# Layer-0 preparation reordered: queries and keys of all tiles first, first head stacked in halves, output buffer not cleared

**Profiler page.** One profiled execution on the slowest core, in us unless ns is written; L12 is line 12 of the kernel. 1 busy time (PEld: TensorE's weight loads), 2 busy tenths in 40 slices (PEclk: granted clock), 3 DMA queues, 4 the chain that ended last, 5 costly groups with the idle time before them and its releaser, 6 DMA issues.

```text
span 812.5 us, 16101 instructions
## 1 busy us (share of the span) xinstructions
PE 730.2 (90%) x4856; PEld 607.5 (75%) x4856; DVE 586.4 (72%) x1050; ACT 549.2 (68%) x1114; POOL 431.9 (53%) x469
## 2 busy tenths in 40 slices
PE   2926999999789999999889599999999999999898
PEld 1614666666658899988678488888888888889687
DVE  5497788788659877883689677777777777767663
ACT  4445999999335666643536788888888888872450
POOL 5154666666243343420469647777677767745310
PEclk9966999999989999999999899999999999999999
DMA  4055663231069000000000000000000000003001
GB/s 142 1 237 203 181 196 64 52 66 38 1 190 238 1 0 0 0 1 1 1 0 1 1 14 14 15 26 13 13 13 26 13 13 13 26 15 117 1 1 52
DMA packets 41736, 40.68 MB, mean 50 GB/s; under 512 B 33312, under 2 KB 36128, under 8 KB 41248
## 3 DMA queue, kind: packets, MB, share of 16 engines
q1 hardware_dynamic: 41696, 40.18, 16.8%
HBM read 23.33 MB, written 9.50 MB: 40 GB/s over the span
## 4 chain that ended last, share of the span: by engine, by line
PE 70%; DVE 12%; ACT 10%; issue 4%; POOL 2%; DMA 1%; ACTq 0%; DVEq 0%; SPq 0%; POOLq 0%
PE PS L153 9%; PE PS L846 8%; PE PS L154 8%; PE PS L155 8%; PE PS L826 5%; PE PS L863 5%; PE PS L821 4%; PE PS L862 4%; PE PS L822 4%; ACT AT L362 4%; ACT AH L361 2%; PE PS L311 2%; PE PS L572 2%; PE PS L312 2%; DVE AL L387 2%
## 5 line engine op out<-in xcount | busy, mean ns | idle before, releaser
L1052 DVE TENSOR_TENSOR PTL<-PS,PTH 128x512 fp32r<-128x512 f32 (+1 forms) x160 | 101.4, 637 | 52.6 <-ACT PTH L975 52.1
L1040 DVE TENSOR_REDUCE NM<-PS 128x1 f32<-128x1024 f32 (+7 forms) x128 | 96.3, 753 | 25.4 <-PE PS L826 25.4
L975 ACT CAST PTH<-PS 128x512 fp32r<-128x512 f32 (+1 forms) x160 | 86.6, 543 | 30.6 <-PE PS L846 27.5
L968 ACT ACTIVATE PB<-PS,NM 128x1024 f32<-128x1024 f32 (+7 forms) x128 | 95.3, 746 | 10.1 <-DVE NM L1040 9.7
L362 ACT ACTIVATE AT<-PS 128x512 f32<-128x512 f32 (+1 forms) x160 | 86.2, 592 | 12.7 <-PE PS L274 12.7
L846 PE MATMUL PS<-IDF,PB 128*128 128x128 f32 x576 | 88.1, 276 | 1.3 <-DVE PTL L1052 1.2
L821 PE MATMUL PS<-KH,QH 128*128 128x512 f32 (+1 forms) x192 | 75.4, 393 | 8.1 <-DVE KL L1764 6.9
L862 PE MATMUL PS<-PTH,KVS 128*128 128x256 f32 x320 | 78.8, 282 | 0.0
L826 PE MATMUL PS<-KH,QL 128*128 128x512 f32 (+1 forms) x192 | 75.9, 396 | 0.0
L863 PE MATMUL PS<-PTL,KVS 128*128 128x256 f32 x320 | 75.7, 281 | 0.0
L846 PEld LDWEIGHTS PS<-IDF,PB 128*128 128x128 f32 x576 | 64.8, 140 | 7.6 <-issue 5.6
(11 more groups left out here) (298 smaller groups left out, 2155.1 us busy)
## 6 DMA issues: line engine op xcount, KB each, us to landing
l_stacks<-SLT SPq DMA_DIRECT2D x16, 512.0 KB, 3.8
LB<-l_rows SPq DMA_DIRECT2D x16, 256.0 KB, 3.4
WO<-in_wo SPq DMA_DIRECT2D x1, 3072.0 KB, 28.2
UP<-in_up SPq DMA_DIRECT2D x4, 640.0 KB, 5.0
DOWN<-in_down SPq DMA_DIRECT2D x4, 640.0 KB, 6.5
WQN<-in_wqn SPq DMA_DIRECT2D x1, 1536.0 KB, 6.6
WV<-in_wv SPq DMA_DIRECT2D x1, 1536.0 KB, 14.6
GU<-in_gu SPq DMA_DIRECT2D x1, 1536.0 KB, 6.7
```

The costliest lines, as they stand in the source:

```text
L968: nc.scalar.activation(p_view(i), s_view(i), ACT.Exp, bias=stat(NM, p, i), accum_out=stat(LS, p, i))\
L975: nc.scalar.copy(PTH[:, n % 5, 0:w], PS[:, PT_BANKS[n % 2], 0:w]).then_inc(sem("a_ph"), 1)
L1040: nc.vector.tensor_reduce(stat(NM, p, i), s_view(i), axis=AX.X, op=ALU.max, negate=True).then_inc(sem("a_m"), 1)
L1052: nc.vector.tensor_tensor(PTL[:, slot, 0:w], PS[:, PT_BANKS[n % 2], 0:w], f(PTH[:, slot, 0:w]), ALU.subtract)\
```

**Starting point.**

| what | before |
|---|---|
| time, median of 3 runs | 815.11 us (814.31 to 815.15) |
| the profiled execution's own time | 814.32 us |
| its span | 812.5 us |
| mean granted TensorE clock | 0.972 |
| PE busy | 730.2 us (90%) |
| VectorE (DVE) busy | 586.4 us (72%) |
| ScalarE (ACT) busy | 549.2 us (68%) |
| GpSimd (POOL) busy | 431.9 us (53%) |

**Reference program.**

```python
x = x + _L0_attn_ref(_layernorm(x, axis=-1), Wq, Wk, Wv, Wo, gamma, beta)
# inside: 16 heads of 16 channels, 1024 tokens
q = (hidden_states @ Wq.T).reshape(b, t, H, D)
k = (hidden_states @ Wk.T).reshape(b, t, H, D)
v = (hidden_states @ Wv.T).reshape(b, t, H, D)
q = _feature_map(q, gamma, beta)      # _layer_norm(q * gamma + beta) over 16 channels
k = _feature_map(k, gamma, beta)
q = q * D ** (-0.5)
attn = jnp.einsum('bqhd,bkhd->bhqk', q, k) ** 2
attn = jnp.where(mask, attn, 0.0)      # causal
o = jnp.einsum('bhqk,bkhd->bqhd', attn, v)
z = jnp.sum(attn, axis=-1)
o = o / (jnp.swapaxes(z, 1, 2)[..., None] + EPS)
```

**Patch.** All instructions below are ahead of the loop over heads, or in its first head.

- GpSimd makes the layer norm's factor and shift for tiles 0 and 1, then for the six others in one go; ScalarE's order of norms, splits and copies is new.
- TensorE projects queries and keys of all tiles, then the values of all tiles. The two bias products of a tile become one, over 33 rows of which 31 are zero.
- The addition of EPS to the sums moves into the square root's bias on ScalarE.
- The normalisations of VectorE go ahead of the slot copies. The subtraction of the first part of the last pair goes from VectorE to GpSimd.
- The first head's stacks are made in halves, the queries' evicted by VectorE, the keys' by ScalarE out of other banks. The second half is made within head 0.
- The stacks of heads 0 and 1, which TensorE makes, are no longer stored to DRAM.
- `OT4` is no longer cleared.

The diff, cut to its core:

```diff
...
@@ -278,13 +278,33 @@
 
         def l0_stack(pe, h, qk):
 
-            if not (isinstance(h, int) and 2 * h + qk == 0):
-                pe.wait_ge(sem("l0_stke"), 2 * h + qk)
+            pe.wait_ge(sem("l0_stke"), 2 * h + qk)
             for tt in range(NT):
                 last = nc.tensor.matmul(PS[:, SPB[tt // 4], (tt % 4) * P:(tt % 4 + 1) * P],
                                         SLT[:, qk, tt, bass.ds(h, 1), :, :].rearrange("p o s d -> p (o s d)"),
                                         IDB[:, :], start=True, stop=True)
             last.then_inc(sem("l0_stk"), 1)
+
+        KSB = (4, 5)
+
+        def l0_first_stack(pe, half):
+
+            for qk, banks in enumerate((SPB, KSB)):
+                pe.wait_ge(sem("l0_slots" if qk else "l0_qslots"), 2 * half + 2)
+                for tt in range(4 * half, 4 * half + 4):
+                    last = nc.tensor.matmul(PS[:, banks[half], (tt % 4) * P:(tt % 4 + 1) * P],
+                                            SLT[:, qk, tt, 0, :, :].rearrange("p s d -> p (s d)"), IDB[:, :],
+                                            start=True, stop=True)
+                last.then_inc(sem("l0_stk"), 1)
+
+        def first_queries(dve, half):
+            dve.wait_ge(sem("l0_stk"), 2 * half + 1)
+            nc.vector.tensor_copy(STK[:, 0, 0, 512 * half:512 * half + 512], PS[:, SPB[half], :])\
+                .then_inc(sem("l0_stke"), 1)
+
+        def first_keys(act, half):
+            act.wait_ge(sem("l0_stk"), 2 * half + 2)
+            nc.scalar.copy(STK[:, 0, 1, 512 * half:512 * half + 512], PS[:, KSB[half], :]).then_inc(sem("l0_k0"), 1)
 
...
@@ -313,7 +333,10 @@
             last.then_inc(sem("l0_av"), 1)
 
         def pe_head(pe, h, p, first=False, final=False):
-            if isinstance(h, int) and h < PE_STACKS:
+            if first:
+                pe.wait_ge(sem("l0_stke"), 1)
+                pe.wait_ge(sem("l0_k0"), 1)
+            elif isinstance(h, int) and h < PE_STACKS:
                 pe.wait_ge(sem("l0_stke"), 2 * h + 2)
             else:
                 pe.wait_ge(sem("l0_st1" if p else "l0_st0"), 16 * (h - p))
@@ -321,6 +344,10 @@
             l0_scores(pe, h, p, 1, (0, 1))
             if not first:
                 l0_av(pe, h - 1, 1 - p, 2)
+            if first:
+                l0_first_stack(pe, 1)
+                pe.wait_ge(sem("l0_stke"), 2)
+                pe.wait_ge(sem("l0_k0"), 2)
             l0_scores(pe, h, p, 2, (0,))
             if first:
                 l0_stack(pe, h + 1, 0)
@@ -351,6 +378,8 @@
 
         def act_head(act, h, p, first=False, final=False):
             for g in range(4):
+                if first and g == 2:
+                    first_keys(act, 1)
                 if not first:
                     act.wait_ge(sem("l0_av"), 4 * (h - 1) + g + 1)
                 for j in range(g + 1):
@@ -408,7 +437,7 @@
             nc.vector.tensor_copy(th(k[:, :, :, 7:8]), th(k[:, :, :, 6:7])).then_inc(sem("l0_slots"), 1)
 
         def dve_stack_out(dve, h, p, qk):
-            dve.wait_ge(sem("l0_stk"), 2 * h + qk + 1)
+            dve.wait_ge(sem("l0_stk"), 2 * h + qk + 3)
             nc.vector.tensor_copy(STK[:, p, qk, :].rearrange("p (b t) -> p b t", b=2), PS[:, SPB[0]:SPB[1] + 1, :])\
                 .then_inc(sem("l0_stke"), 1)
 
@@ -1372,7 +1401,7 @@
                 for qk, done in enumerate(("l0_qslots", "l0_slots")):
                     sp.wait_ge(sem(done), g + 1)
                     for tt in (2 * g, 2 * g + 1):
-                        sp.dma_start(stacks[qk][:, tt], SLT[:, qk, tt].rearrange("p h s d -> p h (s d)"))\
+                        sp.dma_start(stacks[qk][:, tt, PE_STACKS:], SLT[:, qk, tt, PE_STACKS:].rearrange("p h s d -> p h (s d)"))\
                             .then_inc(sem("l0_s2"), 16)
             sp.wait_ge(sem("l0_s2"), 16 * 2 * NT)
             for h in range(2, H0):
...
@@ -1429,15 +1459,26 @@
                                         base=0, channel_multiplier=1).then_inc(sem("ident"), 1)
             nc.gpsimd.affine_select(out=MASKB[:], in_=MASKB[:], pattern=[[-1, P]], compare_op=ALU.is_ge, fill=NEG,
                                     base=0, channel_multiplier=1).then_inc(sem("ident"), 1)
-            ln_pool(pool, 0, SHIFT)
-            pool.wait_ge(sem("wq_hi"), 1)
+            pool.wait_ge(sem("halves"), 3)
+            for a, b in ((0, 2), (2, NT)):
+                n = (b - a) // 2
+                ln_wait(pool, 0, "var", b)
+                nc.gpsimd.tensor_scalar(VE[:, a:b], MV[:, a:b, 1], 1.0, EPS, ALU.mult, ALU.add).then_inc(sem("ln_ve"), n)
+                ln_wait(pool, 0, "ve", b // 2)
+                nc.gpsimd.tensor_tensor(RSTD[:, a:b], VE[:, a:b], HALF[:, a:b], ALU.pow).then_inc(sem("ln_rstd"), n)
+                ln_wait(pool, 0, "rstd", b // 2)
+                nc.gpsimd.tensor_tensor(SHIFT[:, a:b], MV[:, a:b, 0], RSTD[:, a:b], ALU.mult).then_inc(sem("ln_shift"), n)
+                pool.wait_ge(sem("ln_shift"), b // 2 + a // 2)
+                nc.gpsimd.tensor_scalar(SHIFT[:, a:b], SHIFT[:, a:b], -1.0, 0.0, ALU.mult, ALU.add)\
+                    .then_inc(sem("ln_shift"), n)
+            pool.wait_ge(sem("wq_hi"), 2)
             nc.gpsimd.tensor_tensor(WQL[:, :, 2 * D:], WQR[:, :, 2 * D:], f(WQH[:, :, 2 * D:]), ALU.subtract)\
-                .then_inc(sem("wq_lo"), 1)
+                .then_inc(sem("wq_lov"), 1)
             pool.wait_ge(sem("wr_hi"), 1)
             nc.gpsimd.tensor_tensor(WRL[:], WRR[:], f(WRH[:]), ALU.subtract).then_inc(sem("wr_lo"), 1)
 
             for g in range(NT // 2 + 1):
-                if g < NT // 2 - 1:
+                if g < NT // 2:
                     for qk in range(2):
                         pool.wait_ge(sem("l0_p1"), 2 * g + qk + 1)
                         z = Y[:, 2 * g:2 * g + 2, qk]
@@ -1449,8 +1490,6 @@
                     pool.wait_ge(sem("l0_p2"), 2 * g)
                     nc.gpsimd.tensor_tensor(SLT[:, 1, r, :, 6, :], Y[:, r, 1], SLT[:, 1, r, :, 3, :], ALU.subtract)\
                         .then_inc(sem("l0_p3k"), 1)
-            pool.wait_ge(sem("l0_qkv"), NT)
-            nc.gpsimd.memset(OT4[:], 0.0).then_inc(sem("ot4"), 1)
...
@@ -1501,58 +1540,95 @@
 
         @block.scalar
         def _(act):
+            act.wait_ge(sem("ones"), 1)
+            nc.scalar.activation(SD[:, 0, 0, 0:1], VA[:, 0, 0, D0:D0 + 1], ACT.Sqrt)
+
+            def norm(j):
+                act.wait_ge(sem("ln_shift"), 2 if j == 0 else 2 * NT // 2)
+                for tt in (2 * j, 2 * j + 1):
+                    nc.scalar.activation(XN[:, tt, :], X[:, tt, :], ACT.Identity, bias=SHIFT[:, tt:tt + 1],
+                                         scale=RSTD[:, tt:tt + 1]).then_inc(sem("ln_xn"), 1)
+            norm(0)
+            norm(1)
+            ln_act(act, 0, LN_BANKS, (0,))
+            act.wait_ge(sem("wc"), 3)
+            nc.scalar.copy(WQH[:, :, 0:2 * D], WC[:]).then_inc(sem("wq_hi"), 1)
+            norm(2)
+            ln_act(act, 0, LN_BANKS, (1,))
+            act.wait_ge(sem("betac"), 3)
+            act.wait_ge(sem("halves"), 3)
+            nc.scalar.copy(BHL[0:1, :], BETAC[:].unsqueeze(1).to_broadcast([1, H0, 2, D0])).then_inc(sem("beta_hi"), 1)
+            norm(3)
+            ln_act(act, 0, LN_BANKS, (2, 3))
             act.wait_ge(sem("ld_wq"), 16)
             nc.scalar.copy(WQH[:, :, 2 * D:], WQR[:, :, 2 * D:]).then_inc(sem("wq_hi"), 1)
-            for tt in range(NT):
-                if tt % 2 == 0:
-                    act.wait_ge(sem("ln_shift"), tt + 2)
-                nc.scalar.activation(XN[:, tt, :], X[:, tt, :], ACT.Identity, bias=SHIFT[:, tt:tt + 1],
-                                     scale=RSTD[:, tt:tt + 1]).then_inc(sem("ln_xn"), 1)
-            ln_act(act, 0, LN_BANKS, (0, 1))
-            act.wait_ge(sem("wc"), 3)
-            nc.scalar.copy(WQH[:, :, 0:2 * D], WC[:]).then_inc(sem("wq_hi"), 1)
-            act.wait_ge(sem("betac"), 3)
-            nc.scalar.copy(BH[:], BETAC[:].unsqueeze(1).to_broadcast([1, H0, 2, D0])).then_inc(sem("beta_hi"), 1)
-            ln_act(act, 0, LN_BANKS, (2, 3))
+
+            def squares(tt):
+                act.wait_ge(sem("l0_qkv"), tt + 1)
+                if tt >= 2:
+                    act.wait_ge(sem("l0_vr0"), tt - 1)
+                nc.scalar.activation(SQ[:, tt % 2], qk_bank(tt).rearrange("p (n d) -> p n d", d=D0), ACT.Square)\
+                    .then_inc(sem("l0_csq"), 1)
+
+            def deviations(j):
+                r = slice(2 * j, 2 * j + 2)
+                act.wait_ge(sem("l0_vr0"), 2 * j + 2)
+                nc.scalar.activation(SD[:, r, 0, :], VS[:, r, 0, :], ACT.Sqrt, scale=1.0, bias=CST[:, 80:81])\
+                    .then_inc(sem("l0_sd"), 1)
+                nc.scalar.activation(SD[:, r, 1, :], VS[:, r, 1, :], ACT.Sqrt, scale=1.0 / D0, bias=CST[:, 96:97])\
+                    .then_inc(sem("l0_sd"), 1)
+
+            def first_parts(j):
+                act.wait_ge(sem("l0_z"), 2 * j + 2)
```

(207 more changed lines are left out.)

**Forecast.** A chain before layer 0's first scores, its last part bounded by VectorE, was to shrink by 4.5 + 7 + 4.3 + 2.2 + 3 = 21 us, with the heads' loop shifting as a whole: 794 us, range 789 to 800.

**Effect.** Faster: a run takes 1.8% less time than it did.

| what | before | after |
|---|---|---|
| time, median | 815.13 us (4 runs) | 801.00 us (4 runs, 800.74 to 803.03) |
| ratio to before | | 0.9818, 95% interval 0.9801 to 0.9834 |
| span of the profiled execution | 812.5 us | 799.0 us |
| VectorE busy | 586.4 us | 583.7 us |
| GpSimd busy | 431.9 us | 429.9 us |

A forecast was written before the change was run, and what follows sets the result against it.

The forecast's parts named there:

- a way to the other side: Late stack stores, and GpSimd subtractions slowing VectorE's copies, hold up heads 0 to 2: 817 us; slower 0.02.
- slots complete near 47 us: Before layer 0's first scores: slots complete near 47 us, second half's scores near 49, where before about 70.5.
- Relief of VectorE by the moved subtraction: Slot work before the first scores: two residual subtractions, 2.24 us, go from VectorE to GpSimd; 2.2 us gained.
- The memset: Slot copies before the first scores: without it, one copy of 3.81 us takes 0.41, another regains about 1: 4.3 us.
- Earlier start: Layer 0's query and key projections start some 4.5 us earlier: GpSimd chain cut, weights split sooner, no waiting for values.
- the sum of 21: All gains before layer 0's first scores: 4.5 + 7 + 4.3 + 2.2 + 3 = 21 us.
- the date of 33: Layer 0's projections: all queries and keys exist near 33 us, a tile each 1.9 us instead of about 2.9.
- Feeding VectorE sooner: With queries and keys first, about 7 us of sums and normalisations fall into time in which VectorE waited.
- Stacks in halves: Head 0's stacks: halves, with ScalarE evicting keys, hide most of two 1.23 us evictions and their matmuls: 3 us.
- The stores of the stacks: Loop of heads: the store, now 14 heads instead of 16, must end before head 2 and does by estimate.

**Why the prediction was wrong.**

The prediction was 794 us (789 to 800); the kernel took 801.0, against 815.1 before. The direction and the stretch were right, the size was not: 14.1 us gained, not 21. What is said below to be gained or lost by a part is the difference of two ratios to the kernel before, each measured beside its own run, and is uncertain by 2 to 3 us.

**The main cause of the gain.** VectorE bounds the stretch between the last projections and the first scores, and the change feeds it earlier and takes waits out of it. Last queries and keys are squared at 35.53 us, 9.9 us sooner than before (45.43), and the first residual add behind the attention comes 12.6 us sooner. With the values put back beside the queries and keys the kernel took 806.2 us, with head 0's stacks whole 805.8, with the memset put back 805.1. So these parts are worth 6.4, 3.8 and 4.1 us, each taken by itself against the whole change; they need not add up. One gain had no term in the forecast: the additions of EPS that left VectorE took it 2.5 us in the kernel before, the last two of them 0.84 and 0.48 us behind the last squares. They were not put back alone. The timeline of VectorE before:

```profile
47.25 0.84 DVE L1659 TENSOR_TENSOR VS<-VS,CST 128x32 f32<-128x32 f32 x1
```

**The main cause of the shortfall, and the step that failed.** The prediction let GpSimd's subtractions run beside VectorE's slot copies at no cost, and counted a third pair of them (the last tiles' residual, 2.24 us on VectorE) as pure relief. It named a slowdown of the copies by them as a way to the other side, and left it out of the sum. In the new order the slot copies of tiles 0 to 3 run beside seven of GpSimd's subtractions: seven bf16 copies took 1.37 to 1.52 us instead of 0.42 to 0.55, 6.7 us in all. The forecast had the slots complete near 47 us; they were at 56.4, which is 9.4 us late: 6.7 by these copies and 2.5 by the projections. With these subtractions shrunk to 16 or 32 columns (most of those parts not computed), the copies took 0.41 to 0.57 us and the kernel 794.5 us, 6.0 us less by the ratios. The kernel before had only one such copy (1.50 us) besides the one beside the memset. That 794.5 is the forecast time is in part chance: in that kernel's trace the attention ends 18.0 us sooner than before, not 21, and the earlier start still falls short there. In the same way the 14.1 us flatter the forecast: at the end of the attention the gain is 12.6 us.

The Trainium skill, in "SBUF — State Buffer", section "Who interferes with whom", says that VectorE and GpSimd share one pair of SBUF ports, that a VectorE copy in a two-port mode contends for it, and that the one that issues first holds it for its whole instruction while the other "**fully blocks** (not throttle)". The traces agree for the copies: one of 0.42 us took 1.38 beside a subtraction of about 1.3 that had started ahead of it, and 3.26 beside a memset of 3.51. GpSimd lost as well, and there the measurement goes further than "for its whole instruction": a subtraction that takes 1.16 to 1.3 us elsewhere started 0.03 us behind a VectorE instruction at 46.95 us, took 3.74, and ended 1.0 us after the last of six VectorE instructions in a row (49.69 us), not after the first. On this point the measurement decides. The section also says that a VectorE operation with one SBUF input and no such mode does not contend; after the change the normalisation out of PSUM took 1.29 us for two tiles both beside GpSimd's subtractions (at 35.33 us) and with GpSimd idle (at 27.32).

**Relief of VectorE by the moved subtraction, 2.2 us forecast: 0.** With it back on VectorE the kernel took 800.8 us, the same: the three slow copies of tiles 2 and 3 got their 2.9 us back, and the work itself, a longer operation and a wait for GpSimd took 2.8. Its 2.24 us in the kernel before were themselves stretched: with GpSimd idle when they began the two took 1.29.

**The memset, 4.3 us forecast: 3.1 us taken out alone (812.3 us), 4.1 put back (805.1).** The mechanism was right: without the memset the copy of 3.81 us took 0.41. The size was 1 us too large, as a second slow copy was put down to the memset; it ran ahead of it, beside a GpSimd subtraction (56.95 to 58.17 us), and stayed slow without the memset. The timelines of VectorE and of GpSimd before:

```profile
57.09 1.50 DVE L403 COPY SLT<-SLT 128x1536 bf16<-128x1536 bf16 x1
```

```profile
58.12 3.92 POOL L1453 MEMSET OT<- 128x4096 f32 x1
```

Read beside GpSimd's timeline, that one copy would have shown what broke the sum.

**Earlier start, 4.5 us forecast: 2.4.** The first projection moved from 20.15 to 17.74 us (16.5 to 18.4 in the other traces with the same code up to there). The forecast gave no row for the 4.5 us. GpSimd's chain for six tiles in one go took longer than the operations for two tiles suggest: those take 0.19 and 0.72 us, and for six tiles they took 1.09 and 1.33, beside VectorE's work on the weights (GpSimd's timeline after):

```profile
6.88 0.19 POOL L1466 TENSOR_SCALAR VE<-MV 128x2 f32<-128x2 f32 x1 [3.55 <-DVE MV L179]
...
9.42 1.09 POOL L1466 TENSOR_SCALAR VE<-MV 128x6 f32<-128x6 f32 x1 [0.99 <-DVE MV L179]
10.66 1.33 POOL L1468 TENSOR_TENSOR RSTD<-VE,HALF 128x6 f32<-128x6 f32 x1
```

That they were held up there by VectorE was not tried. The last tile's squares came at 35.5 us and the forecast was near 33 for its projection. The forecast's own terms (a start at 15.65 us and eight tiles of 1.9) would give 30.9, so the sum of 21 and the date of 33 did not fit each other.

**Feeding VectorE sooner, 7 us forecast: 6.4** by the ratios with the values put back beside the queries and keys (5.2 by the medians, 4.0 at the residual add in the traces), about 1.0 of it an eighth slow copy that this order brought. Tiles came each 2.0 us as against 1.9 forecast.

**Stacks in halves, 3 us forecast: 3.8** with the stacks made whole, and 3.3 in that kernel's trace up to the third group's scores, once its later start is taken out.

**The stores of the stacks did not hold up head 2,** as forecast: the 15.5 us between the first scores shrink to 12.3 within head 0 by the wait for the second half's keys, and no more is lost up to the end of the attention (12.6).

**What to carry to other kernels.**

Before work is moved from VectorE to GpSimd, or reordered so that both are busy at once, write the two timelines side by side and add to each VectorE copy within SBUF most of the length of the GpSimd operation that it will meet; here that turned 0.42 us into 1.4. When one operation of a group takes a multiple of its siblings' time, ask what GpSimd did in that instant, for each such line by itself. A GpSimd operation that no one waits for can still lie on the critical path, at most of its length (2.8 us of 3.5 and 3.4 of 3.9 for the memset), if the critical engine's copies run beside it.

**What the runs showed of the hardware that was not expected.**

- The slowdown is mutual: a GpSimd subtraction of 128x512 that takes 1.16 us at best took 3.74 us (and 3.33 in another run) when VectorE's two-input operations and copies came one after the other beside it. Both times it ended 1.0 us after the last of them.
- In a row of alternating copies and subtractions each pays: four and then three copies took 1.37 to 1.52 us, and the subtractions 1.33 to 1.61 in place of 1.16.
- Two VectorE subtractions with both inputs in SBUF took 2.24 us in the kernel before, with a GpSimd subtraction starting 0.2 us ahead of them, and 1.29 us in the run where GpSimd was idle when they began.
